# Eight-core fused attention and feed-forward kernel: row 0's stacking transfers on three queues, the zero comparison on VectorE, row 0's maxima between the splits, and a new order

## The chip, the cores and the metric

One program runs on all 8 cores of one Trainium2 chip. Each core works on 4 of the 32 batch rows and, beside them, on 4 rows that every core computes for itself. The metric is the device time in microseconds (us) of the slowest core. The engines are named as in the profile: PE is TensorE (matmul), DVE VectorE, ACT ScalarE, POOL GpSimd, SP SyncE (which here only starts transfers).

## What is computed

```python
h = gelu(einsum('bnk,kd->bnd', unfold(x), weight) + bias)   # 4 tokens of 64 numbers
h = concatenate([h, txt], axis=1)                           # 132 tokens
h = h + attention(layernorm(h))                             # one head, width 64
y = layernorm(h)
sx = einsum('bsh,ndh->bnsd', y, hl_w) + hl_b                # 4 heads of width 16
pad = sx == 0
q, k, v = ...                                               # 4 experts of q for each head
scores = einsum('bnesd,bntd->bnest', q, k) * d ** 0.5 + causal
qkv = where(pad, 0, softmax(scores) @ v)
mixed = sum over experts of qkv * softmax(gates(qkv))
f = layernorm(mixed + resid)                                # resid: sx of batch rows 0 to 3
f = layernorm(fc2(relu(fc1(f))) + f), gated by softmax      # zero inputs masked
return h + f
```

The term `resid` takes the heads of the first four batch rows, which is why each core computes these four as well.

## The kernel before

**Front part.** Eight items (4 own rows, 4 shared ones) go through the tokenizer's convolution, the first layernorm and the one-head attention, in two groups of four: group 0, the own rows, first; group 1, the shared rows, whose results are needed only for the residual, later, between the steps of the rows. Group 0's second layernorm ends in the transposed heads `sxT`.

**The rows.** For each of the four rows PE projects queries and keys (`project(b)`, L1689 and L1690) into bank 0 or 4. The scores need full precision, so the projections are split into three bf16 parts: ACT writes the high part (`high`, L809), DVE the rest (`take_rest`, L1206), ACT the middle part from the rest (`mid`, L814), DVE the low part (`low`, L1211). Transfers lay the parts out under each other in `qstack[b]` and `kstack[b]`, six pairs with 16 partitions each, so that one matmul over 96 partitions adds six products. Tables `Q_PART` and `K_PART` say which part each of the six takes. SP starts most of these transfers (`send_parts`, L553 and L555), POOL some (`send_keys`, L640 and L643); row 0 is divided differently from the others by `POOL_QUERIES`.

**Two passes.** PE's first pass (`pass1(b, k)`, three pieces, L1736 and L1740) gives scores of which DVE takes the row maxima (`row_max(b, k)`, L1218). DVE splits the 16 maxima into three parts too (`split_max`, L1224 to L1230), PE turns them (`turn_max`, L1775), ACT copies them out (`m_out`, L845), and POOL starts a transfer that puts them into `qstack[b]` as three more partitions (`send_maxima`, L665). The second pass (`pass2(b, n)`, four blocks, L1760 and L1766) then yields scores minus maxima, which ACT turns into exponentials (L852); PE weighs the values with them (`weigh_b`, L1798), DVE masks where a head was zero (`mask_out`, with the zero comparison `nz`, which POOL makes at L674), PE turns the result (`turn_out`, L1814). The last four tokens of a row have a path of their own: `tail_scores`, `tail_max`, `tail_turn`, `tail_weigh`, `mask_tail`.

**Token parts.** Gates, mixing, the layernorms and the feed-forward step run per tile of tokens. The table `C_PLAN` gives each step a number for each tile; a step runs on its engine at the call `token_part(n)` with its whole part, in the order of the numbers.

**What sets the order.** Nothing is scheduled at run time: on each engine the functions are called in the order written (`row0` to `row3`, `last_row`), and semaphores join the engines. Each DMA-starting engine works through its own list in the same way. `keep_warm(n, bank)` (L1503) puts n idle matmuls into PE's list; `WARM`, `FILL1` and `C_WARM` hold the counts. In row 0 of before the split of all four rows stands first on DVE and ACT, with group 1's probabilities in between:

```python
split(0); maxima(1); split(1); split(2); tok_max(1); tok_blocks(1); split(3); row0()    # DVE
split(0); exps(1); split(1); split(2); values_out(); ...; split(3); row0()              # ACT
send_keys(0); gather4(1); send_keys(1); send_keys(2); send_keys(3); nz; send_maxima(0)  # POOL
```

## Time and profile before

| | us |
|---|---|
| three timed runs | 97.81, 98.02, 98.82 (median 98.02) |
| the profiled execution's own time | 98.96 |
| span of its slowest core, core 0 | 97.2 |
| spans of the other cores | 94.9 to 95.2 |
| busy on core 0: PE, DVE, ACT, POOL | 82.8, 63.8, 39.6, 34.1 |

The span goes from a core's first to its last instruction; 98.96 - 97.2 = 1.76 us lie around it. The rows of the trace that follow are those of core 0 where no other core is named. PE's busy time holds the idle matmuls too: 71 of them, 21.3 us.

### The profile page before, as it was taken

The numbers are of one execution on the slowest core, as the hardware profiler recorded it, in microseconds if no ns is written. First come the engines' busy times: TensorE is split into PE (matmuls) and PEld (weight loads), VectorE is DVE, ScalarE is ACT, GpSimd is POOL, SyncE is SP. The second block draws the span as 40 slices with busy tenths as digits, with TensorE's granted clock in tenths as the row PEclk, the third lists the DMA queues.
The fourth block names the chain that finished last, engine by engine and source line by source line (L and its number), as shares of the span: only waits on it lengthen the run. The fifth ranks groups of instructions, "written<-read, shape, count | busy, mean of one in ns | idle before, by whom it ended". The sixth has DMA issues, their size and how long they took to land.

```text
span 97.2 us, 1823 instructions; the slowest of 8 cores (94.9 to 97.2 us)
## 1 busy us (share of the span) xinstructions
PE 82.8 (85%) x613; PEld 47.9 (49%) x613; DVE 63.8 (66%) x233; ACT 39.6 (41%) x115; POOL 34.1 (35%) x68
## 2 busy tenths in 40 slices
PE   5999669799889999994779999999997969999500
PEld 1337245376348677662414566656436534655200
DVE  5840674927910727399886782499789999646762
ACT  0602751630335377702247448446755241330310
POOL 7200424000500899893202601000310604559760
PEclk9999999999999999999985999999999999955555
DMA  2967810000000167533333200000000000000001
GB/s 18 309 146 69 290 40 0 0 7 0 0 3 0 49 150 107 115 75 82 93 91 86 70 1 1 9 7 0 0 0 0 3 0 0 0 0 14 0 20 29
DMA packets 6811, 4.57 MB, mean 47 GB/s; under 512 B 2220, under 2 KB 6505, under 8 KB 6802
## 3 DMA queue, kind: packets, MB, share of 16 engines
q1 hardware_dynamic: 5554, 3.39, 15.7%
q10 hardware_dynamic: 576, 0.62, 2.3%
q0 software_dynamic: 672, 0.44, 2.0%
q8 instruction: 5, 0.08, 0.3%
q14 instruction: 4, 0.03, 0.2%
HBM read 2.11 MB, written 0.14 MB: 23 GB/s over the span
## 4 chain that ended last, share of the span: by engine, by line
PE 52%; DVE 26%; ACT 9%; issue 5%; DMA 3%; POOL 2%; DVEq 0%; POOLq 0%
PE bank L1503 10%; PE bank L1760 5%; PE bank L1766 4%; PE bank L1798 3%; DMA qstack<-mpartsT 3%; PE bank L1814 3%; PE bank L1876 2%; ACT probs L717 2%; DVE rest L1206 2%; DVE om L1314 2%; DVE mx L1218 2%; PE bank L1736 2%; PE bank L1899 2%; DVE parts L1211 2%; ACT parts L814 2%
## 5 line engine op out<-in xcount | busy, mean ns | idle before, releaser
L1503 PE MATMUL bank<-idle 128*128 128x512 bf16 x71 | 21.3, 431 | 1.2 <-DVE idle L991 1.2
L608 POOL TENSOR_TENSOR rs<-var,half_neg 128x4 f32<-128x4 f32 (+1 forms) x8 | 9.3, 1172 | 20.5 <-DVE var L1326 18.5
L852 ACT ACTIVATE pT<-bank 128x512 f32<-128x512 f32 x16 | 9.4, 587 | 5.4 <-PE bank L1766 5.1
L1503 PEld LDWEIGHTS bank<-idle 128*128 128x128 bf16 x71 | 6.9, 108 | 9.2 <-issue 4.0
L640 POOL DMA_DIRECT2D kstack<-parts x16 | 8.4, 531 | 6.0 <-ACT parts L809 5.4
L608 POOL TENSOR_TENSOR rstd<-var,half_neg 128x4 f32<-128x4 f32 x4 | 4.1, 1024 | 17.1 <-DVE var L1014 10.1
L1218 DVE TENSOR_REDUCE mx<-bank 128x4 f32<-128x512 f32 (+1 forms) x12 | 7.9, 681 | 0.4 <-PE bank L1740 0.4
L1760 PE MATMUL bank<-masks_sb 128*128 128x512 bf16 x16 | 6.6, 411 | 0.8 <-DMA qstack<-mpartsT 0.8
L1766 PE MATMUL bank<-qstack,kstack 99*128 99x512 bf16 (+1 forms) x16 | 6.6, 414 | 0.0
L1206 DVE TENSOR_TENSOR rest<-bank,parts 128x396 f32<-128x396 f32 x4 | 2.3, 568 | 6.0 <-ACT parts L809 6.0
L665 POOL DMA_DIRECT2D qstack<-mpartsT x3 | 1.8, 615 | 12.3 <-ACT mpartsT L845 12.3
L1736 PE MATMUL bank<-kstack,qstack 96*128 96x64 bf16 (+1 forms) x64 | 5.0, 214 | 0.5 <-DVE mx L1218 0.5
L1736 PEld LDWEIGHTS bank<-kstack,qstack 96*128 96x128 bf16 x64 | 3.8, 105 | 2.7 <-DVE mx L1218 0.9
L1814 PEld LDWEIGHTS bank<-k,u_sb 128*128 128x128 f32 x32 | 4.3, 197 | 0.4 <-DVE u_sb L1241 0.2
L1814 PE MATMUL bank<-k,u_sb 128*128 128x84 f32 x32 | 4.4, 279 | 0.0
L1740 PE MATMUL bank<-masks_sb 128*128 128x256 bf16 (+1 forms) x12 | 3.9, 328 | 0.0
L1211 DVE TENSOR_TENSOR parts<-rest,parts 128x396 bf16<-128x396 f32 x4 | 2.3, 571 | 2.4 <-ACT parts L814 2.4
L717 ACT ACTIVATE probs<-bank,nmax 128x132 f32<-128x132 f32 x8 | 2.3, 371 | 3.6 <-DVE nmax L1024 3.6
L814 ACT ACTIVATE parts<-rest 128x396 bf16<-128x396 f32 x4 | 2.1, 533 | 2.6 <-DVE rest L1206 2.6
L1798 PE MATMUL bank<-pT,va 128*32 128x512 f32 x24 | 3.2, 604 | 0.0
L1899 PE MATMUL bank<-w,zT 64*128 64x80 f32 x10 | 2.9, 405 | 0.4 <-DVE zT L1352 0.4
L1876 PE MATMUL bank<-hT,fc_sb 65*64 65x128 f32 (+1 forms) x8 | 2.5, 399 | 0.8 <-DVE hT L1346 0.8
(251 smaller groups left out, 184.1 us busy)
## 6 DMA issues: line engine op xcount, KB each, us to landing
qstack<-parts SPq DMA_DIRECT2D x22, 66.0 KB, 2.7
k<-in_c SPq DMA_DIRECT2D x1, 522.5 KB
masks_f<-in_masks SPq DMA_DIRECT2D x1, 264.0 KB, 4.9
kstack<-parts POOLq DMA_DIRECT2D x16, 16.5 KB, 3.4
text<-in_txt ACTq DMA_DIRECT2D x2, 128.0 KB, 5.3
tokw_sb<-in_tokw ACTq DMA_DIRECT2D x1, 224.0 KB, 3.5
tokw_sb<-in_tokw SPq DMA_DIRECT2D x1, 192.0 KB, 3.9
kA<-in_ca SPq DMA_DIRECT2D x1, 136.0 KB, 5.7
```

The costliest lines, as they stand in the source:

```text
L608: return pool.tensor_tensor(rs, var, half_neg[0:rows, 0:n], ALU.pow)
L640: pool.dma_start(kstack[b][in_stack(i)], parts[b][0:P:2, part, QH:PCOLS]).then_inc(keys_in[b], 16)
L852: act.activation(pT[b % 2][:, n, :], banks[2 + n % 2][:, :], ACT.Exp).then_inc(s_ex, 1)
L1218: dve.tensor_reduce(dst, banks[k % 2][:, :].rearrange("p (a t) -> p a t", t=keys), axis=AX, op=ALU.max).then_inc(s_p1_free, 1)
L1503: pe.matmul(bank[:, :], idle[:, 0:P], idle[:], start=True, stop=True)
L1736: pe.matmul(bank[:, i * keys:(i + 1) * keys], qstack[b][0:ROWS, n, cols], kstack[b][0:ROWS, n, 0:keys], start=(i == 0), stop=False)
L1760: pe.matmul(bank[:, :], ident_bf, mask_cols, start=True, stop=False)
L1766: pe.matmul(bank[:, :].rearrange("p (h q) -> p h q", h=NE // 2), kstack[b][0:rows, n, 0:MAIN], by_half(b, n, rows), start=False, stop=True ...
L1798: mm = pe.matmul(banks[4][HP * n:HP * (n + 1), :], va[:, b, n, :], pT[b % 2][:, n, :], start=True, stop=True)
L1814: mm = pe.matmul(bank[0:rows, e * OC:(e + 1) * OC], src, c("wo")[:, e * OC:(e + 1) * OC], start=True, stop=True)
L1876: pe.matmul(c_bank(g)[0:D, 0:n], fc_sb[:, D:2 * D], hT[:, g, 0:n], start=True, stop=True).then_inc(s_fc2, 1)
L1899: mm = pe.matmul(dst, zT[g][:, cols], w2[:], start=False, stop=(t == size(g) - 1 or not early(g)))
```

## The change

Row 0's twelve stacking transfers are started by three engines. ACT starts two of them (query 5 and key 0, both of the middle part), behind `high(1)` and ahead of `mid(1)`; POOL starts keys 2, 3, 5 and query 4 (all of the high part); SP the other six. The first pass waits for a third semaphore. The zero comparison `nz` goes from POOL to DVE. DVE and ACT no longer call the split of a row as one; row 0's maxima are taken between the last splits. Orders and counts of idle matmuls change in all rows, and so do numbers in `C_PLAN` (three of its 23 lines are shown).

```diff
-POOL_KEYS = (2, 3, 4, 5)
-POOL_QUERIES = {0: (3, 5)}
-SENDS = 2 * PAIRS - len(POOL_KEYS)
+POOL_KEYS = ((2, 3, 5), (2, 3, 4, 5), (2, 3, 4, 5), (2, 3, 4, 5))
+POOL_QUERIES = ((4,), (), (), ())
+ACT_QUERIES = {0: (5,)}
+ACT_KEYS = {0: (0,)}
...
-    "gates": (11.976, 15.994, 17.41, 18.103),
-    "first": (19.103, 21.179, 26.263, 27.693),
-    "second": (20.68, 24.114, 26.933, 27.696),
+    "gates": (11.976, 15.994, 17.437, 18.103),
+    "first": (20.957, 21.086, 26.161, 27.693),
+    "second": (20.961, 24.117, 26.912, 27.696),
...
-C_WARM = {('turn1', 0): 3, ('turn1', 1): 8, ('second', 2): 2}
+C_WARM = {('turn1', 0): 4, ('turn1', 1): 9}
-FILL1 = {(0, 0): 2, (1, 1): 2, (2, 0): 1}
+FILL1 = {(1, 1): 1}
-WARM = {'text_norm': 5, 'text_norm2': 0, 'inputs': 18, 'text_keys': 1, 'token_norm': 1, 'token_queries': 2, 'probs': 2, 'ones': 2, 'token_probs': 0, 'attended': 8, 'norm2': 3, 'heads': 2, 'parts': 8, 'shared_token_probs': 0, 'tail': 0, 'maxima': 1}
+WARM = {'text_norm': 5, 'text_norm2': 1, 'inputs': 15, 'text_keys': 0, 'token_norm': 0, 'token_queries': 1, 'probs': 3, 'ones': 4, 'token_probs': 3, 'attended': 9, 'norm2': 0, 'heads': 0, 'parts': 7, 'shared_token_probs': 3, 'tail': 3, 'maxima': 0}
...
             send_keys(0)
+            send_keys(1)
             gather4(1)
-            send_keys(1)
             send_keys(2)
+            send_maxima(0)
             send_keys(3)
-            pool.wait_ge(s_hlc, 1)
-            pool.wait_ge(s_kag, KAG.at(0, "sx"))
-            pool.tensor_scalar(nz[:].rearrange("p b t -> p (b t)"), sxT[:, 0:B * S], 0.0, 0.0, ALU.is_equal, ALU.is_equal).then_inc(s_nz, 1)
-            send_maxima(0)
             send_maxima(1)
...
+            def send_stack(b, part):
+
+                act.wait_ge((s_high, s_mid, s_low)[part], b + 1)
+                for i in ACT_QUERIES.get(b, ()):
+                    if Q_PART[i] == part:
+                        act.dma_start(qstack[b][in_stack(i)], parts[b][:, part, 0:QH]).then_inc(s_act_in, 16)
+                for i in ACT_KEYS.get(b, ()):
+                    if K_PART[i] == part:
+                        act.dma_start(kstack[b][in_stack(i)], parts[b][0:P:2, part, QH:PCOLS]).then_inc(s_act_in, 16)
...
-            split(0)
+            high(0)
+            mid(0)
+            high(1)
+            send_stack(0, 1)
+            mid(1)
             exps(1)
-            split(1)
-            split(2)
+            high(2)
             values_out()
+            probs_turned(1)
+            mid(2)
             probs_turned4(1)
-            probs_turned(1)
+            high(3)
             tok_probs(1)
-            split(3)
-            row0()
+            mid(3)
+            tok_turned(1)
+            tail_queries(0)
+            m_out(0)
+            exp_tail(0)
...
+            def nonzero_heads():
+
+                dve.wait_ge(s_hlc, 1)
+                dve.wait_ge(s_kag, KAG.at(0, "sx"))
+                dve.tensor_scalar(nz[:].rearrange("p b t -> p (b t)"), sxT[:, 0:B * S], 0.0, 0.0, ALU.is_equal, ALU.is_equal).then_inc(s_nz, 1)
...
                 row_max(1, 0)
                 row_max(1, 1)
+                row_max(1, 2)
+                tok_h1(1)
+                split_max(1)
                 mask_tail(0)
-                row_max(1, 2)
-                split_max(1)
-                tok_h1(1)
-                tok_center2(1)
                 center2(1)
                 tail_max(1)
+                tok_center2(1)
...
+                norm2(1)
+                tok_norm2(1)
+                mask_tail(1)
                 row_max(2, 0)
-                norm2(1)
+                mask_out(0)
                 row_max(2, 1)
-                mask_tail(1)
-                tok_norm2(1)
-                mask_out(0)
-                row_max(2, 2)
...
-            split(0)
+            take_rest(0)
             maxima(1)
-            split(1)
-            split(2)
+            take_rest(1)
+            nonzero_heads()
+            low(0)
+            low(1)
+            take_rest(2)
             tok_max(1)
+            low(2)
+            row_max(0, 0)
+            take_rest(3)
+            row_max(0, 1)
+            low(3)
             tok_blocks(1)
-            split(3)
-            row0()
+            row_max(0, 2)
+            split_max(0)
+            add_h1(1)
+            tail_max(0)
...
-            ffn_tables()
             residual_weights()
             keep_warm(WARM["attended"], banks[0])
             turn2(0)
+            ffn_tables()
             tok_turn2(0)
...
                 pass1(1, 0)
                 pass1(1, 1)
                 pe.wait_ge(s_rest, B)
+                pass1(1, 2)
                 tail_turn(0)
-                pass1(1, 2)
                 tail_weigh(0)
                 pass2(0, 0)
+                pass2(0, 1)
                 tail_scores(1)
-                pass2(0, 1)
+                turn_max(1)
                 pass2(0, 2)
-                turn_max(1)
                 pass2(0, 3)
                 keep_warm(WARM["tail"], banks[4])
...
             project(0)
             project(1)
+            scores(1)
+            project(2)
+            keep_warm(WARM["parts"], banks[7])
+            project_values()
             tok_scores(1)
-            scores(1)
-            project_values()
-            project(2)
             turn4(1)
-            keep_warm(WARM["parts"], banks[7])
             turn(1)
             project(3)
```

DVE's list from the first split on, before the change (`rest` and `parts` with a row's number are the pieces of the split, `nmax` belongs to group 1's probabilities, `mx0` holds row 0's maxima):

```order
L1206 TENSOR_TENSOR rest0<-bank0,parts0 128x396
L1211 TENSOR_TENSOR parts0<-rest0,parts0 128x396
L1024 TENSOR_REDUCE nmax<-bank2 128x2
L1024 TENSOR_REDUCE nmax<-bank3 128x2
L1206 TENSOR_TENSOR rest1<-bank4,parts1 128x396
L1211 TENSOR_TENSOR parts1<-rest1,parts1 128x396
L1206 TENSOR_TENSOR rest2<-bank0,parts2 128x396
L1211 TENSOR_TENSOR parts2<-rest2,parts2 128x396
L1114 TENSOR_REDUCE k_max<-bank6 16x1
L1118 TENSOR_TENSOR k_q<-kA,k_p 16x16
L1206 TENSOR_TENSOR rest3<-bank4,parts3 128x396
L1211 TENSOR_TENSOR parts3<-rest3,parts3 128x396
```

The same list after the change, from the rest of row 1 on:

```order
L1232 TENSOR_TENSOR rest1<-bank4,parts1 128x396
L1227 TENSOR_SCALAR nz<-sxT 128x528
L1237 TENSOR_TENSOR parts0<-rest0,parts0 128x396
L1237 TENSOR_TENSOR parts1<-rest1,parts1 128x396
L1232 TENSOR_TENSOR rest2<-bank0,parts2 128x396
L1134 TENSOR_REDUCE k_max<-bank6 16x1
L1237 TENSOR_TENSOR parts2<-rest2,parts2 128x396
L1244 TENSOR_REDUCE mx0<-bank0 128x8
L1232 TENSOR_TENSOR rest3<-bank4,parts3 128x396
L1244 TENSOR_REDUCE mx0<-bank1 128x4
L1237 TENSOR_TENSOR parts3<-rest3,parts3 128x396
L1138 TENSOR_TENSOR k_q<-kA,k_p 16x16
```

The three maxima of row 0 came behind the last line of the first piece; now two of them stand ahead of the last `parts3`, and the comparison `nz` stands behind the rest of row 1.

ACT's list from the first high part on, before the change (`probs` are group 1's probabilities):

```order
L809 ACTIVATE parts0<-bank0 128x396
L814 ACTIVATE parts0<-rest0 128x396
L717 ACTIVATE probs<-bank2,nmax 128x132 x2
L717 ACTIVATE probs<-bank3,nmax 128x132 x2
L809 ACTIVATE parts1<-bank4 128x396
L814 ACTIVATE parts1<-rest1 128x396
L809 ACTIVATE parts2<-bank0 128x396
L814 ACTIVATE parts2<-rest2 128x396
```

The same list after the change (`va` are the values):

```order
L820 ACTIVATE parts0<-bank0 128x396
L825 ACTIVATE parts0<-rest0 128x396
L820 ACTIVATE parts1<-bank4 128x396
L832 DMA qstack0<-parts0 16x8x264
L835 DMA kstack0<-parts0 16x4x132
L825 ACTIVATE parts1<-rest1 128x396
L728 ACTIVATE probs<-bank2,nmax 128x132 x2
L728 ACTIVATE probs<-bank3,nmax 128x132 x2
L820 ACTIVATE parts2<-bank0 128x396
L881 ACTIVATE va<-bank1 128x16x16
```

The high part of row 1 came forward, ahead of the probabilities, with the two transfers of row 0 behind it, and the middle part of row 2 no longer follows its high part at once.

DVE's list in row 1, before the change (`u_tail` is the masked tail of row 0, `mparts1` the split maxima of row 1):

```order
L1218 TENSOR_REDUCE mx1<-bank0 128x8
L1218 TENSOR_REDUCE mx1<-bank1 128x4
L1254 TENSOR_TENSOR u_tail<-bank7,nz 128x2x4x2
L1218 TENSOR_REDUCE mx1<-bank0 128x4
L1224 CAST mparts1<-mx1 128x16
L1226 TENSOR_TENSOR mrest1<-mx1,mparts1 128x16
L1228 CAST mparts1<-mrest1 128x16
L1230 TENSOR_TENSOR mparts1<-mrest1,mparts1 128x16
```

The same list after the change:

```order
L1244 TENSOR_REDUCE mx1<-bank0 128x8
L1244 TENSOR_REDUCE mx1<-bank1 128x4
L1244 TENSOR_REDUCE mx1<-bank0 128x4
L1144 RECIPROCAL k_rinv<-bank6 16x1
L1146 TENSOR_TENSOR k_attn<-bank6,k_rinv 16x64
L1148 TENSOR_TENSOR h1k<-k_attn,tok 16x64
L1250 CAST mparts1<-mx1 128x16
L1252 TENSOR_TENSOR mrest1<-mx1,mparts1 128x16
L1254 CAST mparts1<-mrest1 128x16
L1256 TENSOR_TENSOR mparts1<-mrest1,mparts1 128x16
L1280 TENSOR_TENSOR u_tail<-bank7,nz 128x2x4x2
```

The masked tail of row 0 went from between row 1's maxima to behind their split, and the small steps of group 1's tokens (`k_rinv` to `h1k`) came ahead of the split.

## Rows read from the trace of the kernel before

**Rows 1.** Spans and mean granted clocks of two cores.

```profile
core 0: 97.2 us, clock 0.918
core 1: 95.2 us, clock 0.946
```

**Rows 2.** Core 0, PE by stretches: length, busy time, granted clock, DMA share, GB/s.

```profile
50.30:54.40 4.10, 4.10 (x24) 0.58 0.33 80
54.40:82.00 27.60, 26.23 (x246) 1.00 0.02 6
```

**Rows 3.** The same view of core 3.

```profile
50.30:54.40 4.10, 3.96 (x52) 1.00 0.33 86
```

**Rows 4.** Core 0's PE: start, length, instruction, idle time before and its releaser.

```profile
38.21 0.62 PE L1689 MATMUL bank<-sxT,k 128*128 128x132 f32 x4
...
45.25 0.28 PE L1775 MATMUL bank<-masks_sb,mparts 128*24 128x128 bf16 x2 [1.34 <-DVE mparts L1230]
...
49.07 0.39 PE L1760 MATMUL bank<-masks_sb 128*128 128x512 bf16 x1 [0.81 <-DMA qstack<-mpartsT]
...
56.02 0.38 PE L1760 MATMUL bank<-masks_sb 128*128 128x512 bf16 x1
```

**Rows 5.** The same view of core 3.

```profile
48.25 0.39 PE L1760 MATMUL bank<-masks_sb 128*128 128x512 bf16 x1 [0.73 <-DMA qstack<-mpartsT]
...
54.10 0.38 PE L1760 MATMUL bank<-masks_sb 128*128 128x512 bf16 x1
```

**Rows 6.** The chain that ended last, 28 to 34 us: start, length, what.

```profile
28.89 0.43 PE bank L1503 x2
...
30.39 0.45 PE bank L1689 x4
...
31.10 0.51 ACT parts L809
```

**Rows 7.** The same chain, 41 to 50 us.

```profile
43.62 0.96 DVE mparts L1224
...
45.02 0.18 DVE mparts L1230
...
46.25 2.78 DMA qstack<-mpartsT
```

**Rows 8.** POOL's list: the zero comparison.

```profile
42.52 2.02 POOL L674 TENSOR_SCALAR nz<-sxT 128x528 f32<-128x528 f32 x1
```

**Rows 9.** DVE's list: row 1's first cast, and a comparison with zero.

```profile
49.14 0.17 DVE L1224 CAST mparts<-mx 128x16 bf16<-128x16 f32 x1
...
80.48 0.28 DVE L1339 TENSOR_SCALAR fx_nz<-fxT 64x256 f32<-64x256 f32 x1
```

**Rows 10.** The page's groups: busy us, mean ns of one, idle before, releaser.

```profile
L1218 DVE TENSOR_REDUCE mx<-bank 128x4 f32<-128x512 f32 (+1 forms) x12 | 7.9, 681 | 0.4 <-PE bank L1740 0.4
...
L1206 DVE TENSOR_TENSOR rest<-bank,parts 128x396 f32<-128x396 f32 x4 | 2.3, 568 | 6.0 <-ACT parts L809 6.0
...
L717 ACT ACTIVATE probs<-bank,nmax 128x132 f32<-128x132 f32 x8 | 2.3, 371 | 3.6 <-DVE nmax L1024 3.6
L814 ACT ACTIVATE parts<-rest 128x396 bf16<-128x396 f32 x4 | 2.1, 533 | 2.6 <-DVE rest L1206 2.6
```

**Rows 11.** Issues of transfers on ACT's and SP's queue: ns min/median/max, first and last start.

```profile
L688 ACTq DMA_DIRECT2D kA<-in_ca x1: 453/453/453, 2.1 to 2.1; - x1
...
L553 SPq DMA_DIRECT2D qstack<-parts x22: 553/598/1779, 31.6 to 51.9; - x22
```

**Rows 12.** ACT's list: the copy of group 1's turned probabilities.

```profile
38.71 0.57 ACT L727 ACTIVATE probsT<-bank 128x512 f32<-128x512 f32 x1
```

**Rows 13.** Transfers issued from 30 to 36 us: count, size, median us to landing.

```profile
qstack<-parts SPq DMA_DIRECT2D x5, 66.0 KB, 3.4
...
kstack<-parts SPq DMA_DIRECT2D x2, 16.5 KB, 3.0
```

**Rows 14.** The same from 30 to 42 us.

```profile
qstack<-parts SPq DMA_DIRECT2D x11, 66.0 KB, 3.9
```

More of the change, by code:

```diff
@@ new lines @@
+    "nonzero": (19.103, 20.934, 24.177, 26.23),
+    "first": (20.957, 21.086, 26.161, 27.693),
+    "hidden": (18.06, 21.11, 24.18, 26.913),
+    "second": (20.961, 24.117, 26.912, 27.696),
+    "masked": (18.106, 21.179, 26.227, 27.005),
+    "center2": (24.147, 26.82, 26.972, 28.706),
+    "square2": (26.823, 26.909, 27.035, 28.773),
+    "var2": (24.147, 26.23, 26.942, 28.767),
+    "deviation2": (26.82, 26.883, 26.945, 27.633),
+    "head_gates": (26.2, 26.975, 27.157, 28.797),
+    "affine": (26.88, 26.99, 27.603, 27.669),
@@ L1174, in _ @@
             tok_variance()
+            tok_norm()
             center1(1)
-            tok_norm()
             tok_keys()
@@ L1907, in stay_warm @@
                 keep_warm(C_WARM.get((step, g), 0), banks[2])
-            def row0():
-                pass1(0, 0)
-                weigh(1)
-                pass1(0, 1)
-                tok_turn(1)
-                pass1(0, 2)
-                keep_warm(WARM["shared_token_probs"], banks[7])
-                keep_warm(WARM["maxima"], banks[7])
-                tok_weigh(1)
-                tail_scores(0)
-                turn_max(0)
             def row1():
@@ L1961, in row3 @@
                 pass1(3, 0)
[L1962 to L1963 removed]
                 weigh_b(1)
                 tail_scores(3)
+                pass1(3, 1)
                 pass2(2, 0)
[L1967 removed]
                 pass2(2, 1)
                 tail_turn(3)
+                pass1(3, 2)
+                pass2(2, 2)
+                token_part(14)
                 turn_out(1)
+                pass2(2, 3)
                 tail_weigh(3)
[L1972 to L1974 removed]
                 turn_max(3)
+                token_part(12)
                 turn_out(TAIL_TILE)
+                token_part(13)
                 token_part(15)
[L1978 removed]
             def last_row():
+                weigh_b(2)
                 pass2(3, 0)
                 pass2(3, 1)
[L1984 removed]
                 pass2(3, 2)
                 pass2(3, 3)
+                token_part(16)
                 turn_out(ROW_TILES[2])
                 weigh_b(3)
+                token_part(19)
+                token_part(18)
                 token_part(17)
[L1990 removed]
                 turn_out(ROW_TILES[3])
[L1992 to L1993 removed]
             project(0)
             project(1)
+            scores(1)
+            project(2)
+            keep_warm(WARM["parts"], banks[7])
+            project_values()
             tok_scores(1)
[L1999 to L2001 removed]
             turn4(1)
[L2003 removed]
             turn(1)
             project(3)
[L2006 removed]
+            pass1(0, 0)
+            pass1(0, 1)
+            weigh(1)
+            pass1(0, 2)
+            keep_warm(WARM["shared_token_probs"], banks[7])
+            tok_turn(1)
+            tail_scores(0)
+            keep_warm(WARM["maxima"], banks[7])
+            turn_max(0)
+            tok_weigh(1)
             row1()
```

147 lines of the change are left out of this document (60 added, 87 removed).

## The prediction

> **What bounds the kernel now.** I read the spans and clocks of the cores first, then the chain of waits on the slowest core, and then the PE, ACT, DVE and POOL lists of the stage in which the chain changes engine. The cores' own times come first because the metric is the slowest core [rows 1]: core 0 needs 97.2 us, core 1 95.2, and their granted clocks differ (0.918 and 0.946). The two microseconds have one place. From 50.30 to 54.40 core 0's TensorE runs at a granted clock of 0.58, so most of this stretch lies at the lower of its two levels, 1.2 instead of 2.4 GHz [rows 2], while core 3 has 1.00 there [rows 3]. From the first matmul of row 0's second pass to that of row 1's, core 0 needs 56.02 - 49.07 = 6.95 us [rows 4] and core 3 54.10 - 48.25 = 5.85 [rows 5]: the half clock cost 1.10 us. Before it PE stood idle for 1.34 us (ended by DVE) and for 0.81 us (ended by a DMA) [rows 4].
>
> The chain says what these idle times wait for. PE's projections of the heads start at 30.39, ACT's `high(0)` at 31.10 [rows 6]; then ACT and DVE hand rests and parts to one another, the last part of row 3 and row 0's three maxima follow, the split of the maxima ends at 45.20, and its transfer starts at 46.25 and takes 2.78 us [rows 7]. PE's second pass starts at 49.07. So from 31.10 to 45.20, 14.10 us, the kernel waits for a queue of work on two engines, and that is where the change works. From 54.40 to 82.00 PE is busy for 26.23 of 27.60 us [rows 2], so there it is the bound: what is gained before 50 us moves everything behind it, if nothing new stands in the way.
>
> **The change, part by part.** I follow core 0.
>
> *The wait for the weights.* Idle matmuls stand before the first convolution: 18 before, 15 after. At full clock two of them take 0.43 us in the chain [rows 6], 0.215 each: 3 x 0.215 = -0.64. That is the upper end; if the weights land just as the eighteenth ends, the gain is 0. I take -0.64, since the convolution shows no wait of its own behind them.
>
> *Ahead of the projections.* The two idle matmuls at 28.89 go, -0.43 [rows 6]; three more behind them stay under another name. The small FFN tables move in between the turn of the second layernorm and the heads; they fill part of a wait of PE there, and I charge the time of one idle matmul for what is left, +0.20. Sum so far -0.87: `high(0)` starts at 31.10 - 0.87 = 30.23.
>
> *The zero comparison.* On POOL it takes 2.02 us [rows 8], and during that time DVE's first cast of the split takes 0.96 [rows 7]; the same cast for row 1, with POOL quiet, takes 0.17 [rows 9]. So moving the comparison takes 0.79 us from the chain. On DVE nothing shows its price at this size; the same kind of operation, 64 x 256, takes 0.28 [rows 9]; with 528 elements in a partition instead of 256 that makes some 0.5, and POOL's 2.02 is the upper end. It stands between `take_rest(1)` and `low(0)`, where DVE would wait for ACT: 0.5 is hidden; 2.02 would hold `low(0)` and the last two stack transfers by 1.5.
>
> *The walk through the split.* With the page's means (high 0.51 [rows 6]; rest 0.57, low, the same kind of subtraction, counted alike, mid 0.53, one row maximum 0.68, four probabilities 4 x 0.29, half of the 2.3 us of the eight [rows 10]): `high(0)` 30.23 to 30.74, rest to 31.33, `mid(0)` to 31.87, `high(1)` to 32.38. Here ACT issues two transfers. ACT's own queue shows one issue of 0.45; SP's take 0.60 in the middle and 1.78 at most [rows 11]. I take 0.55 each: 33.48. `mid(1)` to 34.0, the probabilities to 35.2, `high(2)` to 35.7, the value copies to about 36.3. Then ACT waits for `turn(1)`. PE's list from the projections to that turn ran from 30.39 to 38.21 [rows 4, 6], 7.82 us. It now holds the same work with one idle matmul less, so it ends at 29.52 + 7.82 - 0.22 = 37.1, later than ACT arrives. ACT copies it (0.57 [rows 12]) to 37.7, `mid(2)` to 38.3, `low(2)` to 38.9, and now row 0's maxima come between the splits: maximum 39.55, rest(3) 40.1, maximum 40.75, `low(3)` 41.3, two small pieces of 0.1 each, maximum 42.1; the split of the maxima without POOL beside it is 4 x 0.17 [rows 9], 42.8. Before it was 45.20: -2.4, of which -0.87 came in, -0.79 is the comparison and -0.74 the new order.
>
> *Are the parts there?* DVE waits for `high(1)` until 32.38, then rest(1) runs to 32.95, the comparison to 33.45, `low(0)` to 34.0. SP issues the last two transfers at 34.0 and 34.64; they land 3.4 and 3.0 later (a query and a key, medians of this stretch [rows 13]), at 37.4 and 37.64. PE comes to `pass1(0,0)` at 37.1 and some 0.7 of `project(3)` (0.62 for its first four products [rows 4]), 37.8. It is tight: with the median of SP's queries over the longer stretch, 3.9, which counts those of the later rows too [rows 14], the last lands at 38.54, and DVE, which is busy until 38.9, loses 0.3.
>
> One rule speaks against this part. The Trainium skill, page "DMA: Bandwidth & Descriptors", section "Issuing engines are not separate DMA queues", says that transfers started by different engines run on the same 16 DMA engines and interleave, and that starting them from several saves only the time of starting. By it ScalarE's two transfers save SP two issues and shorten no landing; what the crowding would cost is the first rival below, and the landings above already come from rows with two queues at work.
>
> *From the maxima to the second pass.* The transfer starts 1.05 us behind the split, as before. On POOL row 3's keys and the comparison no longer stand in front of it; row 3's keys now wait behind it until about 44.5, and nobody needs them before PE's `pass1(3,0)`, near 59. PE's list between 45.25 and 49.07 had 0.81 + 0.23 us idle and loses one fill, and gets the token products, which stood ahead of the maxima's turn: they fit. `pass2(0,0)` at 46.7, still -2.4.
>
> *New waits in rows 1 and 2.* `mask_tail(0)` stands behind row 1's split of the maxima instead of between its maxima. PE's `tail_scores(1)` needs its bank, and behind that stand `turn_max(1)`, row 1's transfer, and two of row 0's blocks. DVE gets to it at about 47.95, PE at 47.4: +0.55. At the end of row 0's blocks three idle matmuls are added and one is removed before `pass1(2,0)`: 2 x 0.215 = +0.43. Row 2's first maximum now follows norms and a mask; from 0 (DVE early) to +0.4; the moved turn and scores fill it, I take 0. The sum is +0.98.
>
> *Row 3 and the tail.* PE has the same list in another order, without idle time; the two idle matmuls near the end go, two join elsewhere. The last steps wait for DVE and POOL as well, so I count 0, between -0.3 and +0.3.
>
> **The sum.** -0.64 - 0.23 - 0.79 - 0.74 = -2.40, and +0.55 + 0.43 = +0.98, together -1.42. The profiled execution took 98.96 us around a span of 97.2 (1.76 outside), 0.94 above the median 98.02. Its half-clock stretch costs 1.10. If that stays, 98.96 - 1.42 = 97.54; if it goes, 96.44. Against the median the same sum gives 98.02 - 1.42 = 96.60. The slowest core without the stretch, 95.2 and the same 1.76, 96.96, lies below all three timed runs, so they too held some of it. PE's idle time before it gets shorter (1.34 to about 0.4, three idle matmuls are put there), so I think that it mostly goes: 96.4.
>
> **The rivals.** *The landing wins.* The three queues crowd the same transfers, as they come earlier together; from 3.9 [rows 14] to 5 us per landing, a quarter more than this stretch shows, PE and the maxima move by 0.3 to 1.3: 96.7 to 97.7. For it: POOL's keys of row 1 now follow row 0's directly. Against it: the medians of 3.0 to 3.4 were measured with two queues already busy [rows 13].
>
> *The half clock comes back.* The new PE waits (0.55 before `tail_scores(1)`) lie in the same place as the old ones. Then +1.1: 97.5.
>
> *Slower: the heads at half clock.* Idle matmuls are taken from before the convolution's norms, the token turns and the heads. If the clock falls there, PE's list from 29.5 to 37.1, on which `turn(1)` and with it ACT hang, runs at the price of rows 4 and 5, 1.10 in 4.10 us, 27%; through the stage to 42.8 (13.3 us) it costs up to 3.6, and 3.0 with 11 us of it: 96.4 + 3.0 = 99.4. The kernel is slower than before from 98.02 - 96.4 = 1.6 us on, 6 us of half clock. Against it: the longest wait ahead of the heads, behind the attention, gets one idle matmul more, nine, and three stay right before the projections.
>
> *The walk gains nothing.* If ACT's two issues are held at SP's longest, 1.78 each, ACT is 2.5 late, of which 0.8 is covered by PE's turn: 96.60 + 1.7, that is 98.3, and the stacking on three queues has done nothing.
>
> **How the numbers follow.** A time within 1% of 98.02 (97.04 to 99.00) is about what a measurement of this kernel can't tell from no change. The forecast, 95.4 to 97.0, has 0.58; its lower end is the sum with no stretch on any core, 96.96 - 1.42 = 95.5. The landing 0.12, a third of it under 97.04; the half clock 0.15; held issues 0.07; heads at half clock 0.08. Faster by over 1%: 0.58, 0.04 of the landing and 0.04 of the half clock make 0.66; within 1% 0.25; slower by over 1% 0.09. The range 95.2 to 97.8 leaves out the last two and the lowest end.
>
> **What the profile after would show.** `high(0)` near 30.2; the comparison on DVE at 0.5, within a wait; the cast of row 0's maxima at 0.17; the split done near 42.8 and `pass2(0,0)` near 46.7; an idle time of PE of about 0.5 us before `tail_scores(1)`, ended by DVE; no stretch below 1.00 between 46 and 80 us. If `high(0)` is on time and the split isn't, the walk was wrong; if the split is on time and row 1's second pass starts later than 53.5, the new waits were dearer; if all that fits and the end doesn't, the tail.

## The result and the profile after

The changed kernel takes 102.31 us (median of 4 runs, 101.95 to 104.19) against 97.99 before: the ratio is 1.041, 95% interval [1.033, 1.050]. The prediction was 96.4 with a range of 95.2 to 97.8. It forecast a gain, and the kernel became 4% slower. Some executions of a program on all cores, whatever the kernel, show a lower clock on the cores of one die and a time some per cent longer; the ratios here compare the others. The profiled execution took 102.59 us; its slowest core is core 7. [rows 1] of before answer to these, spans and mean granted clock of three cores of the changed kernel:

```profile
core 0: 100.1 us, clock 0.874
...
core 3: 98.0 us, clock 0.901
...
core 7: 100.7 us, clock 0.863
```

All eight cores are longer (98.0 to 100.7 against 94.9 to 97.2) at a lower clock (0.862 to 0.901 against 0.918 to 0.946). So the first question is where TensorE's clock fell. PE by stretches on core 7, with the columns of [rows 2]:

```profile
14.50:19.00 4.50, 4.50 (x24) 0.62 0.00 0
30.00:42.00 12.00, 10.44 (x83) 1.00 0.48 91
42.00:46.00 4.00, 3.51 (x18) 0.55 0.28 69
46.00:50.00 4.00, 3.96 (x35) 0.50 0.44 113
50.00:54.00 4.00, 3.49 (x32) 0.50 0.32 81
```

and the same on core 3:

```profile
14.50:19.00 4.50, 4.36 (x21) 0.50 0.00 0
42.00:46.00 4.00, 3.48 (x32) 1.00 0.34 80
46.00:50.00 4.00, 3.15 (x42) 1.00 0.37 93
```

There are two stretches at the lower level, 1.2 GHz. The first, around 15 to 19 us, lies in the attention of group 0, is on all eight cores (0.50 to 0.62), and no core of before has it. It is not on every core of every execution: in the three other runs seven of 24 cores have a span of 94.8 to 95.2 us at a clock of 0.94, as the cores of before. The second begins at 42 to 46 us; seven cores have it, core 3 alone has not, and core 3 is the shortest. What stands before the second, in PE's list on core 7 (the first row of it is the convolution, the second the heads' projections):

```profile
6.32 1.96 PE L1536 MATMUL bank<-xs,tokw_sb 128*64 128x32 f32 x26
...
30.31 0.69 PE L1712 MATMUL bank<-sxT,k 128*128 128x132 f32 x4
...
40.33 0.39 PE L1761 MATMUL bank<-kstack,qstack 96*128 96x64 bf16 x8 [1.55 <-DMA kstack<-parts]
...
46.04 0.30 PE L1848 MATMUL bank<-kstack,qtail 96*32 96x132 bf16 x4 [0.53 <-ACT qtail L861]
...
51.46 0.31 PE L1868 MATMUL bank<-ptT,va 128*32 128x16 f32 x8 [0.51 <-ACT ptT L850]
```

PE waits 1.55 us for a transfer before row 0's first pass (1.08 to 1.59 on the eight cores), which it did not in the kernel before. The chain of waits on core 7 names the transfer, key 4 of row 0, the last that SP issues for it:

```profile
34.77 0.55 SPq L567
...
35.36 4.62 DMA kstack<-parts
...
40.33 0.39 PE bank L1761 x8
```

DVE's list on core 7 has the zero comparison at 0.42 us, and the cast of row 0's maxima at 0.17 instead of the 0.96 of [rows 7]:

```profile
33.84 0.42 DVE L1227 TENSOR_SCALAR nz<-sxT 128x528 f32<-128x528 f32 x1
...
44.75 0.17 DVE L1250 CAST mparts<-mx 128x16 bf16<-128x16 f32 x1
```

So a gain that was forecast is there, and two losses that were not lie on top of it.

### The profile page after: what moved, and what is told of

Its sections match the earlier page's. It is cut to its first block, busy times and chain, and to the rows that moved or that the text cites. A ratio compares the mean times of both kernels' runs of the same rounds, so it can differ in the third digit from the quotient of the medians.

```text
span 100.7 us, 1818 instructions; the slowest of 8 cores (98.0 to 100.7 us)
## 1 busy us (share of the span) xinstructions
PE 85.0 (84%) x610; PEld 50.3 (50%) x610; DVE 64.3 (64%) x234; ACT 39.6 (39%) x115; POOL 30.7 (31%) x65
## 2 busy tenths in 40 slices
DMA packets 6971, 4.57 MB, mean 45 GB/s; under 512 B 2284, under 2 KB 6681, under 8 KB 6962
## 4 chain that ended last, share of the span: by engine, by line
PE 51%; DVE 27%; POOL 8%; issue 5%; DMA 5%; ACT 2%; SPq 1%; DVEq 0%; POOLq 0%
PE bank L1526 10%; POOL rs L622 6%; DMA kstack<-parts 5%; PE bank L1761 4%; PE bank L1785 4%; PE bank L1791 3%; DVE om L1340 3%; PE bank L1591 2%; PE bank L1765 2%; PE bank L1823 2%; PE bank L1536 2%; PE bank L1568 2%; DVE y L1346 2%; PE bank L1839 2%; PE bank L1588 1%
## 5 line engine op out<-in xcount | busy, mean ns | idle before, releaser
L1526 PE MATMUL bank<-idle 128*128 128x512 bf16 x68 | 20.5, 442 | 1.2 <-DVE idle L1011 1.2
L654 POOL DMA_DIRECT2D kstack<-parts x15 | 7.9, 529 | 7.2 <-ACT parts L820 5.1
L1761 PE MATMUL bank<-kstack,qstack 96*128 96x64 bf16 (+1 forms) x64 | 5.6, 229 | 1.8 <-DMA kstack<-parts 1.5
L1791 PE MATMUL bank<-qstack,kstack 99*128 99x512 bf16 (+1 forms) x16 | 7.1, 446 | 0.0
L1785 PE MATMUL bank<-masks_sb 128*128 128x512 bf16 x16 | 7.1, 441 | 0.0
L1765 PE MATMUL bank<-masks_sb 128*128 128x256 bf16 (+1 forms) x12 | 4.4, 365 | 0.0
L1924 PE MATMUL bank<-w,zT 64*128 64x80 f32 x10 | 2.4, 346 | 0.9 <-DVE zT L1378 0.9
## 6 DMA issues: line engine op xcount, KB each, us to landing
kstack<-parts POOLq DMA_DIRECT2D x15, 16.5 KB, 3.5
```

Of the source, the lines that this page charges most:

```text
L654: pool.dma_start(kstack[b][in_stack(i)], parts[b][0:P:2, part, QH:PCOLS]).then_inc(keys_in[b], 16)
L1526: pe.matmul(bank[:, :], idle[:, 0:P], idle[:], start=True, stop=True)
L1761: pe.matmul(bank[:, i * keys:(i + 1) * keys], qstack[b][0:ROWS, n, cols], kstack[b][0:ROWS, n, 0:keys], start=(i == 0), stop=False)
L1765: pe.matmul(late, ident_bf, mask, start=False, stop=True).then_inc(s_p1, 1)
L1785: pe.matmul(bank[:, :], ident_bf, mask_cols, start=True, stop=False)
L1791: pe.matmul(bank[:, :].rearrange("p (h q) -> p h q", h=NE // 2), kstack[b][0:rows, n, 0:MAIN], by_half(b, n, rows), start=False, stop=True ...
```

## Experiments

The theory after the two traces: the first stretch comes from the three idle matmuls that were taken out ahead of group 0's attention, the second from PE's wait for a transfer that row 1's transfers now crowd. Rivals: the new order of the front, a landing that takes its time whatever else moves, or orders in the rows that cost time on their own. Ratios are to the kernel before, run on the same chip.

### The three front idle matmuls back

```diff
-'text_keys': 0, 'token_norm': 0, 'token_queries': 1,
+'text_keys': 1, 'token_norm': 1, 'token_queries': 2,
```

> The changed kernel with three idle matmuls put back ahead of group 0's attention (text_keys 0 to 1, token_norm 0 to 1, token_queries 1 to 2). In the changed kernel all eight cores show TensorE at half clock from about 14.5 to 17.3 or 19 us, and before it none did. Theory A (the three removed idle matmuls let the clock fall): that stretch is gone on all cores, the heads' projections start 0.9 to 1.9 us earlier after the convolution, and the time falls from 102.3 to between 100.3 and 101.4; the second half-clock stretch after 42 us stays. Rival B (the new order of ScalarE's and VectorE's front work is the cause, not the count): the stretch stays and the time is 102.3 to 102.9.

The profiled execution took 99.03 us, less than either case expected; the ratio is 1.011 [1.004, 1.018], from two of five runs (99.03 and 99.23; the others took 102.09 to 115.39). No core is below full clock between 14.5 and 19 us. PE on core 7 by stretches:

```profile
14.50:19.00 4.50, 4.13 (x30) 1.00 0.00 0
42.00:46.00 4.00, 3.45 (x41) 1.00 0.29 73
```

Theory A holds for the first stretch; the new order alone, which this run keeps, does not bring it. The second was expected to stay and did so on one core of eight only (core 3, 0.61 from 42 to 46), though the wait is still there, here on core 7:

```profile
39.87 0.40 PE L1761 MATMUL bank<-kstack,qstack 96*128 96x64 bf16 x8 [1.53 <-DMA kstack<-parts]
```

So the wait alone does not always bring the clock down.

### Six idle matmuls in the wait

```diff
-FILL1 = {(1, 1): 1}
+FILL1 = {(0, 0): 6, (1, 1): 1}
```

> The changed kernel with six idle matmuls (6 x 0.215 = 1.3 us) ahead of row 0's first pass, where PE now stands idle for 1.1 to 1.55 us until the last stacking transfer lands. Theory A (that idle time lets the clock fall at 42 us): the stretch at half clock between 42 and 55 us, seen on seven of eight cores, is gone on all of them and the time falls by 1.5 to 3 us, to 99.3 to 100.8. Rival B (the clock falls for the load that follows, or from the first stretch): it stays, and the time is 102.0 to 102.8, as the idle matmuls lie inside the wait.

99.92 us, 1.017 [1.009, 1.026]. The second stretch is gone on all eight cores, also on those that still have the first, as core 3 here:

```profile
14.50:19.00 4.50, 4.36 (x20) 0.50 0.00 0
42.00:46.00 4.00, 3.47 (x30) 1.00 0.34 82
```

Theory A: without PE's idle time there is no second stretch. Five of eight cores have the first, not all eight, though nothing ahead of it was changed: it differs between executions too.

### Both

> Both edits together. If both half-clock stretches come from missing idle matmuls, no core is below full clock before 80 us, the slowest core has a span of about 95.0, as the undisturbed cores of the changed kernel's own timed runs had, and the time is 96.5 to 97.3, 1 us under before. If only one of the two does, the time is 99.3 to 101.4. If neither, 102.3.

98.61 us in runs from 98.10 to 98.85, 1.002 [0.998, 1.007]. Both stretches are gone, and the whole loss of 4% with them. The slowest core is longer than expected: core 3, span 96.7, where a third stretch shows, while the others lie between 94.2 and 95.5:

```profile
78.00:80.00 2.00, 2.00 (x7) 0.50 0.00 0
```

### Row 1's transfers held

Both `send_parts(1)` and `send_keys(1)` wait for the middle part of row 2:

```diff
+                if b == 1:
+                    sp.wait_ge(s_mid, 3)
...
+                if b == 1:
+                    pool.wait_ge(s_mid, 3)
```

> The changed kernel with all of row 1's stacking transfers held until the middle part of row 2 is done (about 39 us), so that row 0's last transfers have the 16 DMA engines for themselves; GpSimd's small gather goes ahead of them again. In the changed kernel the last transfer of row 0 needed 4.6 us from issue to landing. Theory A (crowding by row 1's transfers, which now come at the same time): it lands in 2.5 to 3.4 us, row 0's first pass starts 1.2 us or more earlier relative to the projections, PE does not stand idle before it for more than 0.4 us, and the second half-clock stretch goes; row 1's own pass may wait by up to 1 us; time 99.5 to 101. Rival B (a key transfer of 16.5 KB needs that long by itself): it lands in 4.2 to 4.6 as before, and the time is 102.3 or more.

The landing is as theory A has it. SP's key transfers on core 7, the second row their time from issue to landing:

```profile
L571 SPq DMA_DIRECT2D kstack<-parts x8: 582/585/1249, 31.6 to 51.5; - x8
...
DMA to landing us min/median/max: 2.0/2.6/2.9
```

The longest is 2.9 us (4.6 in the changed kernel), and PE starts row 0's first pass 8.3 us after the projections (29.46 to 37.77) without a wait, the 8.28 of the prediction's walk. The time is 106.00 us, ratio 1.083 [1.076, 1.091], far from what was expected: row 1's own first pass now waits 1.93 us at 46 us, and the second stretch at half clock is on all eight cores (0.50 to 0.54 from 50 to 54 us). Held that long, the crowding only moves.

### The zero comparison alone, on the kernel before

```diff
 split(0)
 maxima(1)
+dve.wait_ge(s_hlc, 1); dve.wait_ge(s_kag, ...); dve.tensor_scalar(nz, ...)
 split(1)
```

with the three lines taken out of POOL's list.

> The kernel before with one part of the change alone: the zero comparison goes from GpSimd to VectorE, between group 1's maxima and the split of row 1, where VectorE waits 1.28 us for ScalarE. The prediction's term for it: the first cast of row 0's split takes 0.17 us instead of 0.96, the comparison (0.42 us in the changed kernel) lies in the wait, and the second pass of row 0 starts 0.79 us earlier: time 97.2 to 97.7 beside 98.0 to 98.5 of before. Rival: the cast is shorter but PE then waits for something else (the transfer, the tail) and the time stays within 0.3 us.

96.76 us, 0.983 [0.977, 0.990], better than expected. The cast takes 0.17 us, and PE's wait before the turn of the maxima, 1.34 in [rows 4], is 0.57 (core 1):

```profile
43.07 0.17 DVE L1221 CAST mparts<-mx 128x16 bf16<-128x16 f32 x1
```

```profile
43.93 0.28 PE L1775 MATMUL bank<-masks_sb,mparts 128*24 128x128 bf16 x2 [0.57 <-DVE mparts L1227]
```

From the projections to that turn it is 43.93 - 29.68 = 14.25 us, before on core 1 15.02. No core is at half clock from 50 to 54 us, where core 0 was in [rows 2]. That the shorter wait took this away as well fits the gain above 0.8, but is one execution beside one.

### The front idle matmuls taken from the kernel before

> The kernel before without the three idle matmuls ahead of group 0's attention that the change takes away (text_keys 1 to 0, token_norm 1 to 0, token_queries 2 to 1), all else as it was. If the count alone lets the clock fall, a half-clock stretch between 14.5 and 19 us shows on some or all cores and the time rises by 0.9 to 2 us, to 99.0 to 100.5. If it takes the new order of the front as well, no core shows it and the time is 97.8 to 98.5.

Inconclusive in time (97.81 to 99.38, no ratio could be formed), clear in the trace: three of eight cores now have the first stretch, five have not. Core 2, then core 0:

```profile
14.50:19.00 4.50, 4.14 (x24) 0.67 0.00 0
```

```profile
14.50:19.00 4.50, 3.80 (x29) 1.00 0.00 0
```

The count alone is enough to put the clock at risk; whether its order adds to that in the changed kernel, where all eight fell, this run can't say.

### Four idle matmuls in the tail

The changed kernel with both groups, and `('first', 0): 4` added to `C_WARM`.

> The changed kernel with both groups of idle matmuls back (as in the run that had both) and four more (0.86 us) behind the first feed-forward product of the first tile, where PE waits 1.0 us for VectorE's hidden layer. In the run with both, one core (core 3, span 96.7 against 94.2 to 95.5) showed half clock from 78 to 81 us, and the last product came 1.5 us later relative to row 3 than on the others. If this wait is the cause, no core shows half clock before 82 us, the slowest core is at 95.5 or below and the time falls from 98.6 to 96.9 to 97.5. If not, the time stays at 98.4 to 98.9.

97.33 us in runs from 97.05 to 97.47, 0.990 [0.987, 0.993]. The third stretch is gone on all cores; core 3:

```profile
78.00:80.00 2.00, 2.00 (x12) 1.00 0.00 0
```

With thirteen idle matmuls the changed kernel is 1% faster than before. The expected time was met, the spans (94.3 to 95.6) were a little longer. Against what was expected, two cores show half clock before 82 us: cores 1 and 6, ahead of the place of the first stretch. Their convolutions start at 6.02 and 6.03 us, the earliest of the eight (core 1):

```profile
6.02 1.72 PE L1536 MATMUL bank<-xs,tokw_sb 128*64 128x32 f32 x26
...
11.00:14.50 3.50, 3.36 (x12) 0.51 0.40 159
```

### Two queues instead of three

The changed kernel with both groups, and `POOL_KEYS[0] = (2, 3, 4, 5)`, `POOL_QUERIES[0] = (3, 5)`, nothing on ACT's queue.

> The changed kernel with both groups of idle matmuls back, but row 0's transfers divided between SP and GpSimd as before, none on ScalarE's queue. If the third queue brings the parts sooner, PE's first pass of row 0 starts 0.6 us or more later after the projections than the 9.6 us of the run with both groups, and the time is 99.0 to 99.8. If the transfers' engines set the landing (the three queues run into the same 16 engines), the first pass starts within 0.3 us of it, and the time is 98.3 to 98.9; the middle part of row 1 is then done 1.2 us earlier on ScalarE.

100.34 us, 1.019 [1.013, 1.026], 1.7 us more than with three queues. Row 0's first pass starts 40.26 - 29.71 = 10.55 us after the projections on core 7, with three queues 39.46 - 29.67 = 9.79:

```profile
29.71 0.69 PE L1712 MATMUL bank<-sxT,k 128*128 128x132 f32 x4
...
40.26 0.40 PE L1761 MATMUL bank<-kstack,qstack 96*128 96x64 bf16 x8
```

```profile
29.67 0.69 PE L1712 MATMUL bank<-sxT,k 128*128 128x132 f32 x4
...
39.46 0.41 PE L1761 MATMUL bank<-kstack,qstack 96*128 96x64 bf16 x8
```

That is the number of the first case, 0.76 us here and 0.95 on core 0 (10.55 against 9.60), but not its cause: with two queues the parts were there earlier. GpSimd starts row 0's last transfer at 34.94 on core 7, and it lands 3.6 us later, 34.94 + 3.6 - 29.71 = 8.83 us after the projections (8.5 to 8.9 on the eight cores). With three queues SP starts the last one at 34.72, and it takes 4.7: 34.72 + 4.7 - 29.67 = 9.75 (9.2 to 9.8). Late is PE's list ahead of the first pass, which waits for GpSimd's copy of group 1's probabilities; the last line is the same copy with three queues, where PE waits for nothing there (core 7):

```profile
37.74 0.28 PE L1575 MATMUL bank<-kA,probs 128*16 128x128 f32 x1 [0.88 <-POOL probs L617]
...
37.48 0.21 POOL L617 COPY probs<-probs 128x16 f32<-128x16 f32 x1
...
36.41 0.21 POOL L617 COPY probs<-probs 128x16 f32<-128x16 f32 x1
```

On GpSimd ten transfers stand ahead of that copy with two queues and eight with three, and it starts 37.48 - 29.71 = 7.77 us after the projections instead of 36.41 - 29.67 = 6.74: 1.03 us, two issues of 0.52. Six idle matmuls follow in either kernel. So the third queue shortened GpSimd's list and no landing. SP starts six of row 0's twelve in both divisions. (Of GpSimd's four with three queues, key 5 is of the middle part; the section on the change counts it with the high ones.) Core 1 also lost clock between 30 and 42 us (0.86), so the time holds more than GpSimd's list.

### GpSimd's keys of row 1 held a little

Only POOL waits, for the high part of row 2, with the small gather first; three idle matmuls in the wait instead of six; the front's and the tail's as above.

```diff
+                if b == 1:
+                    pool.wait_ge(s_high, 3)
```

> The changed kernel with the three front and the four tail idle matmuls back, three idle matmuls instead of six ahead of row 0's first pass, and GpSimd's key transfers of row 1 held until the high part of row 2 is done, some 1.2 us later than now, with the small gather ahead of them. If row 1's keys are what crowds row 0's last transfers, the first pass of row 0 starts 8.9 to 9.2 us after the projections instead of 9.6, PE's idle time before it stays under 0.4 us, and the time is 96.7 to 97.2 beside 97.3 of the run without the hold. If SP's own queue or the size of a transfer sets the landing, PE waits 0.5 us or more behind the three idle matmuls, and the time is 97.3 or more, above 98.5 if the clock falls there.

97.19 us, 0.986 [0.980, 0.993]; beside the run before it without the hold that is no difference that can be told. But the first pass comes 38.13 - 29.17 = 8.96 us after the projections, straight behind the three idle matmuls (core 0):

```profile
29.17 0.69 PE L1714 MATMUL bank<-sxT,k 128*128 128x132 f32 x4
...
38.13 0.40 PE L1763 MATMUL bank<-kstack,qstack 96*128 96x64 bf16 x8
```

SP's last key of row 0 lands 3.4 us after its issue at 34.22, at 37.62 (3.3 to 3.7 us on the eight cores; 4.1 to 4.7 in the run with both groups, without the hold). GpSimd's keys of row 1 start 35.41 - 29.17 = 6.24 us after the projections instead of 33.90 - 29.18 = 4.72. These 1.5 us of delay, with the gather ahead of them, are enough to end the wait: the keys crowded row 0's last transfers. The three idle matmuls now outlast the landing by 0.2 to 0.6 us, which they cost.

### The masked tail back between row 1's maxima, and both together

```diff
                 row_max(1, 1)
+                mask_tail(0)
                 row_max(1, 2)
...
                 pass1(1, 1)
                 pe.wait_ge(s_rest, B)
+                tail_turn(0)
                 pass1(1, 2)
```

The old places of the two calls go, and so do the three idle matmuls at the end of row 0's second pass.

> The changed kernel with all three groups of idle matmuls back (97.3 us), and in row 1 the masked tail of row 0 back between the row maxima on VectorE, the turn of the tail back ahead of the third piece of row 1's first pass on PE, and the three idle matmuls at the end of row 0's second pass taken out. The prediction priced these new waits at 0.55 + 0.43 us; the run with the idle matmuls showed 6.57 us from row 0's to row 1's second pass against 5.84 before, and 4.31 from the maxima's turn to the second pass against 3.96. If the terms are right, both intervals return to 5.9 and 3.9 and the time is 96.2 to 96.7. Rival: PE has less work there and the clock falls between 46 and 56 us on some cores: 97.5 to 99.

97.79 us, 0.994 [0.990, 0.997], no faster than without the edit. In its profiled execution core 4 had the first stretch (0.50 from 14.5 to 19 us) in spite of the idle matmuls, the only one at that place in the runs that have them. The second pass starts 3.59 us after the maxima's turn instead of 4.31, but row 1's then follows 7.48 later instead of 6.57: PE waits for row 1's split on DVE (core 0, which has no half clock):

```profile
49.30 0.28 PE L1800 MATMUL bank<-masks_sb,mparts 128*24 128x128 bf16 x2 [1.01 <-DVE mparts L1256]
```

The rival came as well: cores 2 and 5 are at half clock from 50 to 52 us (0.50), behind that wait. What each of the two costs, the runs do not separate.

> The edits of the two runs on the hold and on the masked tail together: the changed kernel with the wait and the crowding mended. If both are right their gains add up: 95.7 to 96.3, the fastest of all. If one of them lets the clock fall it is 97 to 99.

97.40 us, 0.987 [0.981, 0.994]: the gains don't add up. The same wait is there (0.67 to 1.01 us on the eight cores), and core 1 is at half clock from 50 to 52 us.

### The comparison and 15 idle matmuls, on the kernel before

> The kernel before with the zero comparison on VectorE (96.8 us) and 15 instead of 18 idle matmuls ahead of the convolution. If the weights have landed, the convolution starts 0.5 to 0.65 us earlier on the mean of the cores and the time is 96.1 to 96.4. If the weights are late or the clock of the first products falls, it is 96.7 or more.

96.38 us, 0.979 [0.970, 0.988], as expected: two of the change's parts alone, and the lowest median of all, though its interval overlaps that of the comparison alone. The convolution starts at 6.28 us on the mean of the eight cores, with 18 (the comparison alone) at 7.28; three idle matmuls are 0.65 us of that.

### New front and row 0, old rows

> The changed kernel's front part and row 0 (third queue, new splits, idle matmuls put back, row 1's keys held a little) with the order, the table of the token parts and the idle matmuls of rows 1 to 3 and of the tail as before. If the new order of the rows is what gives the gain of row 0 back, the first pass of row 0 starts at the same point as in the run with the hold (9.0 us after the projections), row 1's second pass starts 0.5 us or more earlier than there, and the time is 96.2 to 96.8 instead of 97.2. If row 0's early end meets a bound of VectorE's own (the same list whatever the order), the interval from the first pass of row 0 to row 1's second pass stays at 15.4 us and the time is 97.0 to 97.6.

96.91 us, 0.987 [0.982, 0.992], from 96.08 to 98.23. In the profiled execution (96.08) no core is at half clock before 81 us, and all spans lie between 92.9 and 93.4, against 93.7 to 95.6 with the new rows. From the first pass of row 0 to row 1's second pass it is 14.91 us, with the new rows 15.45. So the new order of the rows gives part of row 0's gain back, 0.54 us of it in this interval. In time the two kernels can't be told apart.

## Why the prediction was wrong

The intervals between six places of PE's list, as differences of starts, on cores without half clock in them: before on core 1, the changed kernel with all idle matmuls on core 0, the one with the old rows on core 0. The last two columns are the prediction and the changed kernel itself on core 7, which has half clock. The second pass is taken at its first product of queries and keys; the prediction and [rows 4] take the mask's product, 0.22 us ahead of it.

| from, to (us) | before | all idle back | old rows | predicted | changed |
|---|---|---|---|---|---|
| convolution, projections | 22.68 | 22.74 | 22.73 | 22.6 | 23.99 |
| projections, first pass of row 0 | 9.09 | 9.61 | 8.97 | 8.3 | 10.02 |
| first pass, turn of the maxima | 5.93 | 4.58 | 4.57 | 5.0 | 5.79 |
| turn, second pass of row 0 | 3.94 | 4.31 | 3.71 | 3.85 | 6.21 |
| second passes of rows 0 and 1 | 5.86 | 6.57 | 6.63 | 6.8 | 8.12 |

- *The wait for the weights, -0.64*: right in kind, a little large. Over eight cores the convolution starts at 6.70 on the mean instead of 7.19, -0.49. Something came with it that the term does not hold. In the eight runs of the new kernel with the three front idle matmuls back, the convolution starts at 6.03 us or earlier on seven of 64 cores; these and no others are at half clock from 11 to 14.5 us (0.50 to 0.55), and they need 24.0 us or more to the projections instead of 22.7. With eighteen idle matmuls no core starts before 6.52 and none is low there. That the early start itself lets the clock fall is not shown: on the kernel before with fifteen, cores start at 5.83 and 6.00 without it.
- *Ahead of the projections, -0.23*: this step failed. It priced the two idle matmuls next to the heads and the tables, and not the three further up, ahead of the attention. The rival of the heads at half clock did name idle matmuls taken from the front, at 0.08, but placed the fall from 29.5 us on. Without the three the clock falls at 14.5 to 19 us, and the way from the convolution to the projections got 1.3 us longer on core 7, about 2 on core 0. Putting three idle matmuls back brought 22.74, against 22.68 before.
- *The zero comparison, -0.79*: right for the cast. Alone it moved the turn of the maxima by 0.77 us. In the changed kernel its 0.42 us on DVE are not hidden, as this term has it: they stand in the chain to row 0's last transfer, between the rest of row 1 and row 0's low part (33.84 to 34.26 on core 7), where the sum of the landing did count them. The Trainium skill, page "SBUF — State Buffer", section "SBUF: two separate sides", says that VectorE and GpSimd share one pair of ports under an exclusive lock, which a GpSimd operation that comes first holds for its whole length against a VectorE operation in a 2-port mode or with two SBUF inputs. The casts of 0.96 and 0.17 us agree with that, and so does the end of the long one, 43.62 + 0.96 = 44.58 [rows 7], beside the comparison's, 42.52 + 2.02 = 44.54 [rows 8]; no run here shows the lock itself, nor the mode of the cast.
- *The walk through the split, -0.74*: right up to row 2's low part, which on core 7 ends at 39.77, 0.87 after the predicted 38.9, where `high(0)` had started 1.03 late (31.26). ACT's two issues took 0.64 and 0.59.
- *Are the parts there?* This step failed too. It took landings of 3.4 and 3.0 us from the rows of before, and found the parts in time at 37.64. But the new order makes row 1's high part early: on core 7 GpSimd's keys of row 1 start 4.7 us after the projections, ahead of SP's last key of row 0 at 5.05; in the kernel before, all of row 0's transfers were out at 5.0 and row 1's followed from 5.2 on. That last key landed 4.62 us after its issue, where the prediction had 3.0. With all of row 1 held, the walk's 8.3 us was met on PE's list (8.3 to 8.5 on the eight cores). The rule of the Trainium skill that the prediction cites there, page "DMA: Bandwidth & Descriptors", section "Issuing engines are not separate DMA queues", agrees with the run with two queues: the third queue shortened no landing (9.75 against 8.83 us after the projections on core 7) and saved the time of two issues, 1.03 us. But it saved them on GpSimd and not, as the prediction has it, on SP, whose six issues are six in both kernels. In the kernel before, the last transfer landed 8.3 to 8.5 us after the projections, in the changed kernel 9.2 to 9.7.
- *From the maxima to the second pass, 0*: +0.37 at full clock (core 0 with all idle matmuls back); PE waits 0.32 there for DVE's row maximum and 0.51 for ACT's copy of the tail's probabilities. The turn of the tail had moved behind the third piece of row 1's first pass, which the term gives no price; back ahead of it the interval was 3.59.
- *New waits, +0.98*: +0.71 in this interval. But taking the masked tail back only moved the wait to row 1's split on DVE (1.01 us), so this one place was not the limit. Which of DVE's steps is, no run shows.
- *Row 3 and the tail, 0 within 0.3*: a wait of 1.0 us before the first tile's second feed-forward product (0.8 before) let the clock fall on one core of eight, until four idle matmuls filled it.
- *The half clock mostly goes*: wrong, and this is the largest error: 3.7 of the 4.3 us of loss went with two groups of idle matmuls (102.31 to 98.61, each beside a before of 98 to 98.5). The rivals had the landing (0.12), the half clock (0.15) and a low clock ahead of row 0 (0.08), as separate cases with one price each. Landing and half clock were one case: the late landing made PE idle, and with that idle time filled the second stretch was gone on all cores. The low clock ahead of row 0 came on top, from the front's missing idle matmuls. With three groups of idle matmuls back the sum of terms, -1.42, comes out at 97.33 - 98.21 = -0.88.

What stays open: why the wait of 1.5 us before the first pass let the clock fall on seven cores of the changed kernel and on one of the kernel with the front mended. Fixing the first stretch changed the second without touching its wait, and the runs don't say how. What they add is that the one core which fell there in the kernel with the front mended, core 3, is also the only one that was at half clock earlier (0.52 from 11 to 14.5 us); the same holds for core 1 of the run with two queues. But core 0 of before fell at 50 us without an earlier fall [rows 2].

## What to carry to other kernels

Here an idle matmul cost nothing as long as it stood within a wait, and 0.2 to 0.6 us where three outlasted it; taking three out cost microseconds, far from the stage that the change is about. A transfer's landing time is a row of the kernel that it was measured in: when a change makes the next stage's data early, its transfers run beside the last ones of this stage (4.62 us here, 2.9 with them held), and the landing must be priced with them. A later start of the next step does not show a later landing: where the run with two queues started late, the landing was early and another engine's list was long. Parts of a change are best tested alone: here two of them gave 2%, and the whole lost 4%.

## What was not expected of the hardware

The clock fell after short waits, none of them over 0.7 us between 9 and 14.5 us on core 7, when some of the idle matmuls between them were gone; whether it fell differed from core to core of one execution. One and the same cast of 16 numbers per partition took 0.96 us beside a GpSimd operation and 0.17 without. SP's 16.5 KB key transfers landed after 2.0 to 4.6 us in the changed kernel (core 7), and after 2.0 to 2.9 with row 1's transfers held.
